# Staggered start addresses in SBUF for the tiles of a four-layer graph kernel

## What was changed

`STEP` is 8 floats, 32 bytes. Ahead of every tile of a lane or unit an unused tile of 32 bytes per partition is allocated, and one ahead of `adjT_lo` and `w_lo`; in `n_hi` and `n_lo` 32 bytes are left between the lanes. No instruction is added or removed, and no shape of an operand changes.

```diff
+STEP = 8
+        def shift(name):
+            sb(f"ahead_of_{name}", [P, STEP])
+
         def per_lane(name, shape, dt=F32):
-            return [sb(f"{name}{k}", shape, dt) for k in range(LANES)]
+            tiles = []
+            for k in range(LANES):
+                shift(f"{name}{k}")
+                tiles.append(sb(f"{name}{k}", shape, dt))
+            return tiles
...
-        adjT_hi, adjT_lo = sb("adjT_hi", [P, C, N], F32R), sb("adjT_lo", [P, C, N], F32R)
+        adjT_hi = sb("adjT_hi", [P, C, N], F32R)
+        shift("adjT_lo")
+        adjT_lo = sb("adjT_lo", [P, C, N], F32R)
...
-        w_hi, w_lo = sb("w_hi", [P, QK + 1, P], F32R), sb("w_lo", [P, QK + 1, P], F32R)
+        w_hi = sb("w_hi", [P, QK + 1, P], F32R)
+        shift("w_lo")
+        w_lo = sb("w_lo", [P, QK + 1, P], F32R)
...
-        n_hi_both, n_lo_both = sb("n_hi", [P, LANES, C, P], F32R), sb("n_lo", [P, LANES, C, P], F32R)
-        n_hi, n_lo = ([both[:, k, :, :] for k in range(LANES)] for both in (n_hi_both, n_lo_both))
+        n_hi_both, n_lo_both = sb("n_hi", [P, LANES, N + STEP], F32R), sb("n_lo", [P, LANES, N + STEP], F32R)
+        n_hi, n_lo = ([both[:, k, 0:N].rearrange("p (c d) -> p c d", d=P) for k in range(LANES)]
+                      for both in (n_hi_both, n_lo_both))
...
-                            pe.matmul(block_out, lap[:, c, rows], n_hi_both[:, :, c, :],
+                            pe.matmul(block_out, lap[:, c, rows], n_hi_both[:, :, c * P:(c + 1) * P],
```

More of the change, by code:

```diff
@@ L390, in sem @@
             return ctx.enter_context(nc.semaphore(name))
+        def shift(name):
+            sb(f"ahead_of_{name}", [P, STEP])
         def per_lane(name, shape, dt=F32):
-            return [sb(f"{name}{k}", shape, dt) for k in range(LANES)]
-        def per_unit(name, shape, dt=F32):
-            return [sb(f"{name}{u}", shape, dt) for u in range(UNITS)]
+            tiles = []
[3 more added lines that the diff above has]
+            return tiles
+        def per_unit(name, shape, dt=F32):
+            tiles = []
+            for u in range(UNITS):
+                shift(f"{name}{u}")
+                tiles.append(sb(f"{name}{u}", shape, dt))
+            return tiles
         At_f, A_f = sb("At_f", [P, C, N]), sb("A_f", [P, C, N])
         adj_hi, adj_lo = sb("adj_hi", [P, C, N], F32R), sb("adj_lo", [P, C, N], F32R)
-        adjT_hi, adjT_lo = sb("adjT_hi", [P, C, N], F32R), sb("adjT_lo", [P, C, N], F32R)
+        adjT_hi = sb("adjT_hi", [P, C, N], F32R)
+        shift("adjT_lo")
+        adjT_lo = sb("adjT_lo", [P, C, N], F32R)
         lapT_hi, lapT_lo = sb("lapT_hi", [P, C, N], F32R), sb("lapT_lo", [P, C, N], F32R)
@@ L700, in emit @@
                     for c in range(h * HC, (h + 1) * HC):
-                        mm = pe.matmul(block_out, lapT_hi[:, c, rows], n_lo_both[:, :, c, :],
+                        mm = pe.matmul(block_out, lapT_hi[:, c, rows], n_lo_both[:, :, c * P:(c + 1) * P],
                                        start=False, stop=c == C - 1, skip_group_check=True)
```

## What the kernel has to compute

```python
# layer 0, five times (out_matrix = in_matrix = adj)
m = einsum('nm,bmd->bnd', adj, h)
u3 = h @ u3_w.T + u3_b
z = sigmoid(concat(m, m) @ w3_w.T + w3_b + u3)
r = sigmoid(concat(m, m) @ w4_w.T + w4_b + u3)
hv = tanh(concat(m, m) @ w5_w.T + w5_b + (r * h @ u5_w.T + u5_b))
h = (1.0 - z) * h + z * hv
# layer 1: relu([x, A'x, (2A'A'-1)x, the same again] @ Theta1 + bias), A' = adj transposed
# layer 2
A = exp(8.0 * tanh(x @ q @ (x @ k).T / sqrt(128) / 8.0)) * adj
out = (A / sum(A, -1)) @ x @ v
# layer 3: x @ W0 + (L x) @ W1 + (2 L L x - x) @ W2 + bias, L the scaled Laplacian of adj
```

## Baseline

| | |
|---|---|
| time, median of 3 runs | 138.24 us (137.78 to 140.54) |
| profiled execution, its own time | 137.65 us |
| span of its slowest core | 135.8 us (all cores: 135.0 to 135.8) |
| TensorE matmul busy | 129.5 us, 95%, 1,072 matmuls |
| TensorE weight load busy | 127.6 us, 94% |
| VectorE / ScalarE / GpSimd busy | 100.0 / 91.8 / 51.2 us |
| granted TensorE clock | 0.99 to 1.00 of full speed on every core |
| DMA | 4.99 MB, nearly all before 20 us |

### One profiled run, no edit

How to read it: one execution, slowest core, us unless ns; L and a number is a source line. 1 busy time by engine, 2 the same in 40 slices (tenths; PEclk the granted TensorE clock), 3 DMA queues, 4 the chain that set the end, 5 groups by cost and what they waited for, 6 DMA issues and landing times.

```text
span 135.8 us, 3062 instructions; the slowest of 8 cores (135.0 to 135.8 us)
## 1 busy us (share of the span) xinstructions
PE 129.5 (95%) x1072; PEld 127.6 (94%) x1072; DVE 100.0 (74%) x337; ACT 91.8 (68%) x242; POOL 51.2 (38%) x69
## 2 busy tenths in 40 slices
PE   6999999999999999999999999999999999999950
PEld 6989999999999999999999999999999999999950
DVE  0369999598998779677999798075895989613682
ACT  3576999787797776989976674434599696645100
POOL 1000004978430478659395424941220263710000
PEclk9999999999999999999999999999999999999996
DMA  4999810000000320000000000000000000000022
GB/s 110 201 273 255 309 35 5 0 5 0 0 1 5 40 37 0 5 2 0 2 0 5 2 0 0 5 0 0 0 2 5 0 0 5 0 0 0 5 77 77
DMA packets 3423, 4.99 MB, mean 37 GB/s; under 512 B 592, under 2 KB 1744, under 8 KB 3408
## 3 DMA queue, kind: packets, MB, share of 16 engines
q1 hardware_dynamic: 3408, 4.79, 13.9%
HBM read 4.26 MB, written 0.53 MB: 35 GB/s over the span
## 4 chain that ended last, share of the span: by engine, by line
PE 86%; DMA 5%; DVE 4%; ACT 1%; SPq 1%; issue 1%; DVEq 0%; ACTq 0%
PE bank L566 10%; PE bank L573 10%; PE bank L567 10%; PE bank L545 7%; PE bank L550 7%; PE bank L546 7%; PE bank L540 6%; PE bank L629 5%; PE bank L745 5%; DMA At_f<-adjT 5%; PE bank L665 3%; PE bank L666 3%; DVE x_nat L1042 2%; PE bank L733 2%; PE bank L734 1%; PE bank L735 1%
## 5 line engine op out<-in xcount | busy, mean ns | idle before, releaser
L1128 POOL TENSOR_TENSOR t_lo<-hT,t_hi 128x256 fp32r<-128x256 f32 x16 | 11.7, 741 | 34.2 <-ACT t_hi L797 34.2
L1132 POOL TENSOR_TENSOR rstd<-rstd,neg_half 128x2 f32<-128x2 f32 x12 | 8.5, 709 | 21.6 <-DVE rstd L1036 21.5
L566 PE MATMUL bank<-adjT_hi,n_hi 128*128 128x256 f32 x64 | 16.6, 283 | 0.0
L567 PE MATMUL bank<-adjT_lo,n_hi 128*128 128x256 f32 x64 | 16.3, 280 | 0.0
L963 DVE TENSOR_TENSOR n_lo<-bank,n_hi 128x256 fp32r<-128x256 f32 x24 | 9.9, 419 | 6.9 <-ACT n_hi L797 6.7
L797 ACT ACTIVATE n_hi<-bank 128x256 fp32r<-128x256 f32 x24 | 9.2, 383 | 5.1 <-PE bank L666 2.8
L573 PE MATMUL bank<-adjT_hi,n_lo 128*128 128x256 f32 x64 | 12.2, 282 | 0.0
L567 PEld LDWEIGHTS bank<-adjT_lo,n_hi 128*128 128x128 f32 x64 | 12.1, 189 | 0.0
L566 PEld LDWEIGHTS bank<-adjT_hi,n_hi 128*128 128x128 f32 x64 | 12.1, 188 | 0.0
L545 PE MATMUL bank<-m_hi,w_hi 128*128 128x256 f32 x40 | 11.9, 302 | 0.0
L963 DVE TENSOR_TENSOR q_lo<-bank,q_hi 128x256 fp32r<-128x256 f32 x24 | 10.1, 421 | 1.9 <-ACT q_hi L797 1.3
(11 more groups left out here) (168 smaller groups left out, 479.6 us busy)
## 6 DMA issues: line engine op xcount, KB each, us to landing
At_f<-adjT SPq DMA_DIRECT2D x4, 256.0 KB, 6.7
A_f<-adj SPq DMA_DIRECT2D x1, 1024.0 KB, 9.8
late_raw<-late_w SPq DMA_DIRECT2D x1, 576.0 KB, 10.4
x_in<-x SPq DMA_DIRECT2D x2, 256.0 KB, 4.4
out<-x_nat SPq DMA_DIRECT2D x4, 128.0 KB, 1.7
w_raw<-w_w SPq DMA_DIRECT2D x1, 256.0 KB, 7.8
dinv_row<-dinv_scratch SPq DMA_DIRECT2D x1, 256.0 KB, 5.0
u_raw<-u_w SPq DMA_DIRECT2D x1, 128.0 KB, 7.0
```

The source lines that it names most:

```text
L566: pe.matmul(b1, n_hi[k][:, c, :], mat_hi[:, c, own], start=start and c == 0, stop=False)
L567: pe.matmul(b1, n_hi[k][:, c, :], mat_lo[:, c, own], start=False, stop=False)
L1128: pool.tensor_tensor(t_lo[k][:, own], hT[u][:], t_hi[k][:, own].bitcast(F32), ALU.subtract)\
```

## Measured

Change in run time: +0.51%.

| | before | after |
|---|---|---|
| time, median of 8 runs each | 138.13 us (137.62 to 141.34) | 138.64 us (138.28 to 139.05) |
| ratio | | 1.0051, 95% interval 1.0026 to 1.0076 |
| spans of the profiled execution | 135.0 to 135.8 us | 135.7 to 136.5 us |

The change makes the kernel slower by half a per cent, some 0.7 us. It is within 2 per cent, but clear of the noise, and it goes the other way than forecast. Two runs of the kernel before, at 140.54 and 141.34 us, fell in a slower state of the chip; the ratio leaves them out, and so it is larger than that of the two medians.

A forecast was written before the change was run, and what follows sets the result against it. TensorE's time from one matmul to the next was taken as the bound. A tenth to a quarter of at most 3.6 us, 0.4 to 0.9 us, was to be gained, giving 137.6 us, between 135.2 and 139.0.

The forecast's parts named there:

- TensorE bounds the kernel: Wherever changed tiles are read: TensorE has 86 per cent of the chain, never idling between 20 and 95 us.
- Up to 5 ns per matmul: Possible cost from reads meeting in one memory part, over some 730 matmuls in busy stretches; 3.6 us at most.
- busy stretches: 12 to 80 us and 95 to 112 us, with some 730 matmuls; VectorE and ScalarE busy four fifths of the time.
- busy against quiet: Matmul spacing with VectorE and ScalarE busy four fifths, 0.12 us, against VectorE busy 9.13 and ScalarE 6.96 of 15 us, 0.1125.
- its two rows, 0.12 and 0.1125 us: Spacings per 256-column matmul: two in 0.24 us in the busy stretch, four in 0.45 us in the quiet one.
- An offset at the start soon loses its meaning: Engines walk through tiles at unequal speeds from unequal starts, so only 0.4 to 0.9 us is gained.
- a tenth to a quarter of 3.6 us: Expected gain, 0.4 to 0.9 us, out of 5 ns from each of some 730 matmuls in the busy stretches.
- The strongest other way: Reads off the old boundary touch one more piece; quiet spacing rises 5 ns over some 400 matmuls: 138.2 + 2.0 = 140.2 us.
- The second figure given with it: About 142 us, if the spacing in the busy stretches rises as well as in the quiet ones.

## Afterwards

### Why the prediction was wrong

The forecast was 137.6 us, a gain of 0.4 to 0.9 us, by start addresses that keep the engines' reads apart. Measured was 138.64 against 138.13 us, a loss of 0.5 per cent (interval 0.3 to 0.8). The range of 135.2 to 139.0 us and the 77 per cent for "within 2 per cent" hold it, but the direction was wrong.

**The main cause.** A matmul reads two things from SBUF, the moving operand (256 columns that stream through the array) and the weights (loaded into it beforehand). When both begin 64 bytes apart mod 128, and go on doing so from one fp32r matmul to the next, TensorE can start one every 113.4 ns. In a kernel that only repeats such matmuls in series of 24, it starts one every 116.6 to 120.2 ns at every other distance tried, and one every 118.2 to 119.0 with the distance changing from one to the next. The kernel before had this distance in nearly all its matmuls, because its large tiles are all multiples of 256 bytes and a few small ones happened to lie between the groups. The stagger gives high and low part, lane and unit different starts, and so destroys it: the share of spacings at or under 115 ns falls from 36 to 13 per cent, the 690 spacings between fp32r matmuls that were compared add up to 85.76 instead of 84.85 us, and the time rises with them. Four runs show it. The same tiles inserted with steps of 256 bytes cost nothing (ratio 1.0001, interval 0.9984 to 1.0018), and neither does moving every tile together by 32 bytes (1.0011, interval 0.9992 to 1.0029). Moving just the low parts of adjT and w by 32 bytes costs the whole (1.0052). And with moving operands and weights brought to distance 0, nothing being staggered, the kernel is slower still (1.0078), though by half of what the steady series would give.

**"TensorE bounds the kernel, and what can change is the time from one matmul to the next."** Right: VectorE's and ScalarE's busy times moved by 0.2 and 0.1 us, and the sum of the matmul spacings accounts for the loss.

**"Up to 5 ns per matmul are lost in the busy stretches, to reads that meet because all begin at one place mod 256."** This is the step that failed, twice over. The tiles did not begin at one place: adjT was at 128, n and the units' tiles at 192, the gate weights at 0, and the addresses could have been summed up from the tile sizes. And busy against quiet was the wrong contrast. One core of the kernel before runs a quiet stretch of layer 1 (its second mix for the first lane, from 83 us on) at 117.8 ns while the other seven run it at 113.3 to 113.6, and five cores run the first mix of layer 0 at 113.3 to 113.5, one of them with VectorE busy 3.92 of 4 us (9 to 13 us). With TensorE alone and with VectorE and ScalarE at work beside it, a series of 24 with the moving operand at 128 and the weights at 192 took 2.77 us both times. What differs between the stretches is how often the matmuls keep the good distance long enough to settle. Taken from each moving operand to the next matmul's weights, it had been kept for at least six matmuls in 86 of the 350 spacings at that distance between 20 and 80 us, and in 34 of 60 between 80 and 95 (means of the cores). Where it had been kept, the mean is 114.9 ns in the busy stretch and 114.7 in the quiet one. The forecast looked at one core only, where this can't be told from the other engines' work. Its contrast was rough too: its two rows, 0.12 and 0.1125 us, differ by 7.5 ns and not by 5, each chain piece being rounded to 0.01 us.

By the Trainium skill ("SBUF — State Buffer", section "SBUF: two separate sides"), TensorE and ScalarE have ports of their own and wait on no other engine, which speaks against that step. The series with 128 against 192 agrees, with 2.77 us alone and beside the other engines; whether their work had a part at 192 against 0, where the spacing went from 113.4 to 117.8 ns in the round with them, isn't separated. The same page (section "A bandwidth-pool intuition that's wrong") gives LDWEIGHTS, the load of the weights, a second, independent read port. One would take from it that the distance between the two reads makes no difference; here it alone moved the spacing from 113.4 to 120 ns, and the measurement decides.

**"An offset at the start soon loses its meaning, as the engines walk at unequal speeds; a tenth to a quarter of 3.6 us is gained."** For reads of different engines no run here tests this. The two reads whose distance mattered are both TensorE's, and an offset between them lasts as long as the series does: in the first mix each core of the kernel before keeps one pace for some 27 matmuls. The 3.6 us to win were not there: nothing at all was won in the busy stretches, where two matmuls take 0.24 us before and 0.23 to 0.24 after.

**"The strongest other way: a start off the old boundary costs 5 ns in the quiet stretches too, 140.2 us."** The time did go to that side and by that number (113 to 118 or 120 ns), but not by that mechanism and only with a third of the size (0.7 us of 2.0). With all tiles moved 32 bytes together the kernel took 137.58 against 137.55 us. And only a third of the spacings stood at the faster pace before, so there were 0.9 us to lose and not 2.0. The second figure given with it, 142 us with the busy stretches up as well, is added up wrong: 138.2 + 2.0 + 3.6 is 143.8. The time came nowhere near either.

### What to carry to other kernels

Before moving tiles, write down the start of each operand that one matmul reads, mod 256, and read from the trace how far apart in time successive matmuls start, on all cores; the distance between an instruction's own operands can matter where the distance between neighbours' tiles doesn't. Where a kernel is bound by TensorE and most of its matmuls run at one of two paces, try to place all moving operands at one residue mod 256 and all weights 64 bytes from it, and keep the sizes of what is allocated multiples of 256 bytes, so that a small tile added in front doesn't undo it. That such a layout would beat the kernel before, which has the distance nearly everywhere but changes sides between the mixes (128 against 192) and the gates (192 against 0), was not tried. A layout costs half a per cent here: test it with a control in which each inserted tile is rounded up to 256 bytes.

### What the runs showed of the hardware

- Two steady paces, 113.3 and 117.8 ns, for the same fp32r matmuls at the same addresses, at a granted clock of 1.00: in one execution of the kernel before, five cores took the first and three the second through 27 matmuls. In one case a short stop changed the pace: with all tiles moved by 32 bytes, one core ran this mix at 118 ns, had two spacings of 186 and 223 ns in its middle, and three matmuls later went on at 113.3.
- Distances of 64 mod 128 bytes between moving operand and weights allow the faster one; distance 0, with 118.4 to 120.1 ns, and 96, with 118.2 to 120.2, are the slowest. Why 64 mod 128 stays open. Whether it is the weights of the matmul itself or those of the next that count isn't shown either, since in the series both lie alike. What decides between the two paces at 64 or 192 against 0 stays open too, the other engines' work included; 128 against 192 was at 113.3 to 113.4 in all three rounds.
- A pace takes a few matmuls to settle. In the kernel before, with the distance taken from the moving operand to the next matmul's weights, spacings at the good distance are 115 ns or less in 66% of cases once it has been kept for six matmuls, and in 25% of cases otherwise. Taken to the matmul's own weights the shares are 43 and 22%, which points to the next one's weights but doesn't prove it.
